# Filler matmuls ahead of ten waits of TensorE in the first two and last two batches of a decoder layer

## The diff under test

Filler products (128x128 bf16, as those of before) are issued ahead of waits of TensorE: 200 ahead of the first stacked keys and queries, 40 more in iteration 0 ahead of step 8 and in iteration 1 ahead of step 14 of the first half, 30 ahead of the transposed maxima of self batches 0 and 1 and of the last cross batch, 50 ahead of the first self `scores`, 40 more (80 in all) ahead of the last cross batch's `scores_for_max`, 64 ahead of the last batch's transposed tokens, and 48 ahead of its places. Besides, two pairs of semaphores become one each (`room_cleared` and `names_cleared` are now `cleared`, with its count raised by one transfer; `scale_chain` gives way to the chain of `setup`).

```diff
+FILL_STACK = 200
+FILL_SPLIT = 40
+FILL_MAX = 30
+FILL_SCORES = 50
+FILL_X2 = 64
...
                 if T.cross:
-                    fill(pm[:, 0, 0:P], FILL_QUERIES)
+                    fill(pm[:, 0, 0:P], FILL_QUERIES if b < B - 1 else FILL_QUERIES + FILL_SPLIT)
+                elif b == 0:
+                    fill(pm[:, 0, 0:P], FILL_STACK)
...
         def transpose_max(T, b):
+            if not T.cross and b < 2:
+                fill(ps[:, 0, 0:P], FILL_MAX)
+            if T.cross and b == B - 1:
+                fill(A.pp[:, 0:P], FILL_MAX)
             wait(pe, T.nm_split, b + 1)
...
         def scores(T, b, par, h):
 
+            if h == 0 and b == 0 and not T.cross:
+                fill(ps[:, 0, 0:P], FILL_SCORES)
             if h == 0:
...
                 fill(C.pp[:, 0:P], FILL_PLACES)
+            else:
+                fill(A.pp[:, 0:P], FILL_PLACES + FILL_PLACES)
             wait(pe, chosen_ready, b + 1)
...
             for s in range(H + LAG):
+                if i == 0 and s == EARLY + A_KEYS + 2:
+                    fill(ps[:, 0, 0:P], FILL_SPLIT)
+                if i == 1 and s == C_QUERIES + 2:
+                    fill(ps[:, 0, 0:P], FILL_SPLIT)
                 if has(i, 0) and s < H:
...
+                    if i - 2 == B - 1:
+                        fill(A.pp[:, 0:P], FILL_X2)
                     wait(pe, C.ln_done, i - 1)
...
                 if i - 2 == B - 1:
-                    pool.wait_ge(room_cleared, 16 * E)
+                    pool.wait_ge(cleared, 16 * (E + 1))
```

More of the change, by code:

```diff
@@ L380, in attention @@
     largest_all_ready = sem("largest_all_ready")
-    scale_chain = sem("scale_chain")
     logits_read = sem("logits_read")
@@ L387, in attention @@
     rest_ready = sem("rest_ready")
-    room_cleared = sem("room_cleared")
+    cleared = sem("cleared")
     owner_ready = sem("owner_ready")
     slot_ready = R.slot_ready
-    names_cleared = sem("names_cleared")
     scattered = R.scattered
@@ L470, in iteration @@
             if i == 1:
-                sp.dma_start(R.name_d.rearrange("(p n) o -> p (n o)", p=P), unnamed[:]).then_inc(names_cleared, 16)
+                sp.dma_start(R.name_d.rearrange("(p n) o -> p (n o)", p=P), unnamed[:]).then_inc(cleared, 16)
             if i == B:
@@ L508, in iteration @@
                     sp.dma_start(R.xs_d[bass.ds(row, P + S)].rearrange("(n p) d -> p n d", p=P),
-                                 R.zeros[:].unsqueeze(1).to_broadcast((P, (P + S) // P, D))).then_inc(room_cleared, 16)
+                                 R.zeros[:].unsqueeze(1).to_broadcast((P, (P + S) // P, D))).then_inc(cleared, 16)
         schedule(iteration)
@@ L600, in iteration @@
                 if i == 3:
-                    pool.wait_ge(names_cleared, 16)
+                    pool.wait_ge(cleared, 16)
                 for k in range(TOP):
@@ L1300, in scales @@
             dve.wait_ge(largest_all_ready, 1)
-            c = Steps(dve, scale_chain, 3, 0)
-            c.link(dve.tensor_scalar(power[:], largest_all[:], LEAST, None, ALU.max))
-            c.link(dve.tensor_scalar(power[:].bitcast(I32), power[:].bitcast(I32), EXPONENT, None, ALU.bitwise_and))
+            setup.link(dve.tensor_scalar(power[:], largest_all[:], LEAST, None, ALU.max))
+            setup.link(dve.tensor_scalar(power[:].bitcast(I32), power[:].bitcast(I32), EXPONENT, None, ALU.bitwise_and))
             scale, unscale = (t[:].rearrange("p e m -> p (e m)") for t in (R.scale, R.unscale))
-            c.link(dve.reciprocal(scale, power[:]))
-            c.done()
+            setup.link(dve.reciprocal(scale, power[:]))
             dve.tensor_scalar(unscale, power[:], 1.0 / W_SCALE, None, ALU.mult)
```

## The program it belongs to

```python
q = q * sigmoid(gate)
attn = softmax(where(causal, q @ k.T / sqrt(16), -inf));  x = layernorm(x + (attn @ v) @ w_out)
a = softmax(where(mask == 0, -1e9, Q @ K.T / sqrt(256))); x = layernorm(x + (a @ V) @ Wo + bo)
g = softmax(x @ Wr); top2_w, top2_idx = top_k(g, 2); top2_w = top2_w / sum(top2_w)
out = relu(einsum('bsh,ehf->bsef', x, W1)) @ W2   # of the two chosen experts
x = layernorm(x + sum(out[top2_idx] * top2_w))
```

## Where the time went without the edit

| | before |
|---|---|
| median of 3 runs | 851.87 us (851.6 to 857.46) |
| the profiled execution, its own time | 853.34 us |
| its span in the trace | 851.6 us |
| PE busy / DVE busy / ACT busy | 79% / 70% / 43% |
| mean granted clock of TensorE | 0.914 |

### Profiler output for the unedited kernel

One profiled execution on the slowest core, in us unless ns is written; L12 is line 12 of the kernel. 1 busy time (PEld: TensorE's weight loads), 2 busy tenths in 40 slices (PEclk: granted clock), 3 DMA queues, 4 the chain that ended last, 5 costly groups with the idle time before them and its releaser, 6 DMA issues. The chain is left out here.

```text
span 851.6 us, 16729 instructions
## 1 busy us (share of the span) xinstructions
PE 674.1 (79%) x6344; PEld 531.6 (62%) x6344; DVE 594.5 (70%) x1261; ACT 363.1 (43%) x624; POOL 194.1 (23%) x224
## 2 busy tenths in 40 slices
PE   4259689888888987988897877653799999999940
PEld 3136467666666765766665544352599989999930
DVE  3563666686686775875866626344899988999866
ACT  1004134444345344443443451401566665576614
POOL 2312022115223241261160230312011211211210
PEclk9578889999999999999999998866799999999975
DMA  4755875565777749747655150627978888987562
GB/s 136 87 110 138 119 114 101 109 79 125 131 125 87 126 96 143 91 109 126 77 113 107 40 75 2 135 55 188 270 250 280 297 275 272 297 284 252 184 222 99
DMA packets 105078, 126.07 MB, mean 148 GB/s; under 512 B 13864, under 2 KB 94408, under 8 KB 105000
## 3 DMA queue, kind: packets, MB, share of 16 engines
q1 hardware_dynamic: 89208, 98.12, 53.6%
q10 hardware_dynamic: 11360, 17.57, 7.0%
q0 software_dynamic: 4432, 9.33, 3.0%
HBM read 84.51 MB, written 14.91 MB: 117 GB/s over the span
## 5 line engine op out<-in xcount | busy, mean ns | idle before, releaser
L957 ACT ACTIVATE p<-ps 128x384 f32<-128x384 f32 (+1 forms) x256 | 131.8, 543 | 97.6 <-PE ps L718 50.2
L1112 DVE TENSOR_REDUCE cross_mx<-pm 128x2 f32<-128x512 f32 x128 | 84.3, 686 | 56.6 <-PE pm L682 56.5
L1623 PE MATMUL ph<-xTt,w 128*128 128x256 f16 (+1 forms) x1152 | 111.0, 258 | 0.0
L1635 PE MATMUL py<-w,hid 128*128 128x256 f16 x936 | 105.9, 273 | 0.0
L1623 PEld LDWEIGHTS ph<-xTt,w 128*128 128x128 f16 x1152 | 97.7, 100 | 10.3
L1635 PEld LDWEIGHTS py<-w,hid 128*128 128x128 f16 x936 | 91.2, 98 | 10.4
L1115 DVE TENSOR_REDUCE self_mx<-pm 128x3 f32<-128x384 f32 x128 | 68.3, 553 | 32.8 <-PE pm L687 31.5
L1673 ACT ACTIVATE hid<-ph 128x512 f16<-128x512 f32 (+1 forms) x96 | 49.6, 517 | 82.4 <-PE ph L1623 82.4
L1592 POOL DMA_INDIRECT home_y<-yt,home x39 | 37.4, 958 | 191.5 <-DVE yt L1817 187.0
L686 PE MATMUL pm<-self_ks,self_qs 96*128 96x128 bf16 (+1 forms) x256 | 50.8, 255 | 28.1 <-DMA self_ks<-self_kp 16.5
L625 POOL DMA_INDIRECT sorted_x<-x,slot x32 | 31.5, 985 | 134.0 <-DVE slot L1261 126.7
(11 more groups left out here) (297 smaller groups left out, 1212.2 us busy)
## 6 DMA issues: line engine op xcount, KB each, us to landing
raw<-w SPq DMA_DIRECT2D x48, 1024.0 KB, 6.2
raw<-w ACTq DMA_DIRECT2D x16, 1024.0 KB, 7.2
self_qs<-self_qp SPq DMA_DIRECT2D x48, 128.0 KB, 4.7
cross_ks<-cross_kp SPq DMA_DIRECT2D x48, 128.0 KB
cross_qs<-cross_qp SPq DMA_DIRECT2D x48, 128.0 KB, 4.6
self_ks<-self_kp SPq DMA_DIRECT2D x42, 128.0 KB, 7.7
yg<-home_y SPq DMA_DIRECT2D x8, 512.0 KB, 7.7
xin<-sorted_x SPq DMA_DIRECT2D x15, 256.0 KB, 6.4
```

The source lines that it names most:

```text
L957: act.activation(p[:, h % (2 * FOUR), 0:n], ps[:, h % 2, 0:n], ACT.Exp).then_inc(exp_done, 1)
L1112: last = dve.tensor_reduce(T.mx[:, :, h], bank.rearrange("p (t k) -> p t k", t=TT), X, ALU.max)
L1623: last = pe.matmul(o, w1[:, u, a, k, f * P:(f + 1) * P], xT[:, u, b, k, 0:n_rows], start=(n == k == 0), stop=(n == len(PRODUCTS) - 1 and k ...
L1635: last = pe.matmul(py[:, u, t * D:(t + 1) * D], hid[:, u, a, f, t * P:(t + 1) * P], w2[:, j % 3, b, f], start=(f == n == 0), stop=(f == FT ...
```

## On the chip

Slower: a run takes 0.68% more time than it did.

The kernel with the change took 864.2 us in the median (852.8 to 870.55, 20 runs), the one before 852.89 us (849.43 to 864.21, 20 runs). The ratio is 1.0068, with a 95% interval from 1.004 to 1.0097. That ratio leaves out the runs that lie over 1.5% above the fastest, and here these are seven of the slower ones, so the medians are further apart (1.013) than it says.

A forecast was written before the change was run, and what follows sets the result against it. TensorE's order was taken to set the time in the touched stretches up to about 575 us. A loss of 3.7 us less gains of 4.7 made it 1 us faster: 850.5 us, range 845.5 to 856.

The forecast's parts named there:

- a sum over the stretches with new fillers: Whole kernel: 3.7 us lost at the first filler less 4.7 us gained elsewhere, so 1 us faster.
- The first filler's length: Wait for the first stacked keys: 200 products last about 14 us, end near 42.5, 5.5 us late; 3.7 us lost.
- The gains of the first batch: First batch: 1.8 us back from 37.0 to 42.6, about 1.5 us at the self scores.
- the self scores: First batch, 63.0 to 70.3 us, at 0.50 of the clock: become paced by ScalarE, about 1.5 us gained.
- The gain at the second batch's wait: Wait of the second batch, filled with added products: about 0.7 us gained.
- The gain of the last batches: Last batches: about 1.5 us at the last cross scores and about 1 us at the last transposes and logits.
- the last cross scores: Last batches, 512.8 to 520 us, at 0.59 of the clock: 80 products fit the 5.13 us wait, about 1.5 gained.
- the last transposes and logits: Last batches, behind the wait that ends at 562.46 us: about 1 us gained.
- The experts behind: The experts, behind the last batches: no change in time.
- a filler that overruns by little: First filler, milder case: it overruns its wait by little, and the time is near 847 us.
- Its slow side: First filler overruns in full, clock falls again before the scores: near 856 us; slower by over 1% had chance 0.07.

## Afterwards

### Why the prediction was wrong

**It asked where the change acts, and took the middle as untouched.** The prediction forecast 850.5 us, from a sum over the stretches with new fillers that came out 1 us faster. The median was 864.2 us against 852.9. The main cause lies in the middle batches, in which the change adds nothing and which the sum put at nothing. In the profiled execution each full iteration there took 61.45 us in place of 59, since TensorE's granted clock fell to 0.50 (of the two levels 1.2 and 2.4 GHz the lower) for 6.8 us behind a thin stretch (one in which TensorE is busy for only 2.68 of 4.5 us), and for 3.4 us at the transposed tokens and logits. The five middle iterations, the last of them shorter, took 303.6 us against 293.2, which is 10.4 of the 11.9 us between the two spans. The 20 times form two groups, and the upper one, with 12 of them, lies 10 us above the lower one (866.5 against 856.5). That its other eleven executions had the same spells is inferred from their clock: 0.918 in place of 0.944 is about 46 us more of slow time (an estimate from the clocks and spans), and the middle of the profiled one had 48. With the first filler at 200 products as it was, and fillers at four waits of each middle iteration, no spell was left there, the middle took 296.0 us, and the kernel took 855.7 us. The rest of the loss, the 3.6 us between the lower group and the kernel before, goes with the first filler's overrun.

**The first filler's length was nearly right, and its cost was put too high.** It was forecast to last 14 us, to end near 42.5 and to cost 3.7 us. It lasted 13.48 us and the first product began at 41.46, 4.5 us late, of which 2.25 were left where the next batch's tokens are transposed (44.88 against 42.63). With 110 products, which fit into the wait, the way to the first cross products was 5.5 us shorter, and the kernel took 852.4 us with no execution of ten over 857; with 155 it took 854.9.

**The gains of the first batch were there, and the overrun ate them.** The forecast for the first batch was a loss of 2.2 us: 3.7 lost at the first filler, 1.5 gained at the self scores. To the first cross product the kernel needed 105.4 us against 105.2, so the head came out even. From the first self score to the next batch's first product it took 10.7 us (64.25 to 74.95) in place of 11.8 (62.96 to 74.73), 1.1 us gained, and another 1.0 was gained ahead of the scores, where the sum had no term; together they make up for the 2.25.

**The gain at the second batch's wait, put at 0.7 us, was a loss.** The stretch from the first cross product to the places of batch 0 (the products that give its tokens their places among the experts, the end of a batch's work here) took 86.2 us against 83.5. Before, the clock had been low (0.54) while TensorE only waited for the stacked cross operands, and at full speed behind it. After, the fillers ran fast, ended early, and left 3.26 us of idle time; the clock was at 0.56 in the 6.6 us of work behind. With 60 products in place of 40 at that wait, 2.13 us were left, the clock stayed at 1.00 behind it, and the stretch took 84.6 us. Yet the length of the gap does not settle it: in the kernel with fillers at two waits of the middle a like gap of 3.13 us was followed by 1.00, and the stretch took 82.4.

**The gain of the last batches was right in sum at its place, and hardly seen in the whole.** Forecast were 2.5 us (1.5 at the last cross scores, 1 at the last transposes and logits); it was 3.0 us in the trace (84.3 against 87.3), 1.0 up to the places of the batch before the last and 2.0 behind them. With the head's fillers alone the kernel took 867.4 us, 0.9 more than the upper group of the whole change. And with the tail's fillers alone the kernel took 853.7 us and no less than before: in its profiled execution the middle had three iterations of 61.5 us, which cost more than the tail gave. The experts behind, forecast not to change, took 284.0 us against 282.4 in the profiled executions; no run shows whether that is more than chance.

**Without the overrun the time was not near 847 either.** That was the forecast for a filler that overruns by little. With 110 products it did not overrun, and the kernel took 852.4 us. Its profiled execution was 6.4 us ahead at the first cross product (98.8 against 105.2) and gained 3.0 in the last batches, but lost 1.9 on the way to the places of batch 0 and 6.3 in the middle (299.5 against 293.2). So gains and losses of the touched stretches could not simply be added up.

**The range failed for the same reason as the sum.** Its slow side, 856 us, was the first filler's overrun and one more fall of the clock before the scores. It held three of the eight times of the lower group (852.8 to 858.9), and none of the upper one. The spread of the kernel before, 849.4 to 864.2 us in 20 runs, was a hint that executions of one kernel differ by more than the stretches at issue are worth; only its first three runs, with 857.46 among them, were at hand.

**What was shown and what stays open.** Shown: that the loss beyond the overrun is the slow spells of the middle, as they go when its waits are filled; and that the change makes them frequent through the fillers of the first two iterations, the head (upper group in 4 of 4 runs with these alone, 0 of 10 with those of the last batches, the tail, alone) and the length of the first one (12 of 20 at 200 products, none of 10 at 110; of 10 at 155 one came near it, 861.9 us at a clock of 0.921). The change did not create them: three iterations had them with the tail alone, and of 59 executions of the kernel before, three took over 861 us; the clock of two of these is on record, 0.896 and 0.901, where executions under 859 us have 0.904 to 0.922. Not shown: why the longer head leads into the pattern more often. The thin stretch ahead of the fall is the same before and after, 2.68 us busy of 4.5 us, and with the tail alone one execution has it with a fall behind it in its third middle iteration and without one in its fourth. So its idle share alone does not decide. The Trainium skill, in "TensorE: Matmul & The Clock Gate", section "What's actually happening", says that the chip judges TensorE's activity on a clock of its own that does not restart with the kernel. By that rule the same stretch can be caught or missed, and the traces agree: the fall came in one kernel and not in the other after equal work. A shift of the head would then alter which executions are caught; that is argued from the rule, and no run here varied the moment alone.

### What to carry to other kernels

A filler has to match its wait in both directions: one that is too long costs each product that overruns (60 ns here), and one that is too short can leave a gap at full clock, after which the work itself runs at half. Before filling the rare long waits, look at the short ones that come back in every iteration: here these cost 2.5 us in each of four iterations when the clock fell, more than the two ends together had to give. Where the times of one kernel fall into groups, set the granted clock of each run beside its time before explaining a difference of medians.

### What the runs showed of the hardware

- The clock fell without any long wait. No single wait in the stretch ahead of the fall was over 0.79 us; several short ones together left TensorE idle for 1.8 of 4.5 us. The same stretch was also passed without a fall, so this alone does not bring it about. In the kernel after, the timeline of TensorE with the idle time ahead of each:

```profile
212.75 0.39 PE L724 MATMUL ps<-cross_qs,cross_ks 102*128 102x256 bf16 x2 [0.63 <-ACT p L976]
214.94 0.23 PE L691 MATMUL pm<-self_ks,self_qs 96*128 96x128 bf16 x1 [0.79 <-DVE self_mx L1134]
216.30 0.39 PE L724 MATMUL ps<-cross_qs,cross_ks 102*128 102x256 bf16 x2 [0.47 <-ACT p L976]
217.36 0.41 PE L709 MATMUL self_pp<-identb,self_np 128*48 128x128 bf16 x2 [0.66 <-DVE self_np L1148]
```

  The Trainium skill, in "TensorE: Matmul & The Clock Gate", section "HAM oscillation — how this bites in real kernels", describes a clock that falls anew at each step of a loop, at its wait for a DMA. The pattern here is of that kind, but it began at waits for VectorE and ScalarE, each under 0.8 us.

- The pattern repeats itself. With the two spells an iteration took 61.4 to 61.5 us each time, in eleven iterations of three kernels, and the spells came at the same place of each (about 25.4 and 52.7 us behind the places that open it), while iterations without a spell took from 58.8 to 60.2 us. With the tail's fillers alone it ended after three iterations; what ends it was not found.

- What a spell costs depends on what waits behind it. A fall of 3.4 us ahead of the wait for the stacked cross queries cost nothing (59.00 us an iteration), one of 6.8 us there cost 1.4 us, and one of 3.4 us at the transposed tokens, with no such wait behind it, cost 1.0 us.

- A program of the same instructions can differ by 10 us of 860 from one execution to the next, in code that the change left alone, and the granted clock (0.94 or 0.92) differs with it.
